# Fused Swin blocks: variance by one matmul, reciprocal root as ln and exp in PSUM, and a new order of the parts on every engine

## The chip, the cores and the metric

One core of one Trainium2 chip runs the whole program. The metric is the device time of one execution in microseconds, as the median of three runs.

## What is computed

An image batch of 8 x 64 channels x 64 x 64 pixels goes through four layers: a non-local attention, a second attention, two Swin blocks and an adaptive 9 x 9 blur. The change touches the Swin blocks alone:

```python
t = layernorm(t, pe_g, pe_b)
for i, shift in enumerate((0, SHIFT)):
    t = _block(t, H, W, shift, mask if shift > 0 else None, ...)

def layernorm(x, g, b, eps=1e-05):
    mu = x.mean(-1, keepdims=True)
    var = ((x - mu) ** 2).mean(-1, keepdims=True)
    return (x - mu) * jax.lax.rsqrt(var + eps) * g + b

def _block(x, ...):                       # windows of 8 x 8 pixels, 8 heads of 8 channels
    h = layernorm(x, n1g, n1b)            # then rolled by the shift, cut in windows
    q, k, v = h @ qw + qb                 # q times HD ** -0.5
    attn = softmax(q @ k.T + bias + mask) # exact: the row's maximum is taken off
    x = shortcut + (attn @ v) @ pw + pb
    h2 = layernorm(x, n2g, n2b)
    return x + (gelu(h2 @ f1w + f1b) @ f2w + f2b)
```

A token's 64 channels lie on 64 partitions, so a mean over channels is a sum over partitions, which only TensorE can do quickly. The first block has three norms for each token (`pe`, `norm1`, `norm2`), the second has two.

## The kernel before

The program runs four stages one behind the other, with barriers between them: `_attention0`, `_attention1`, `_swins`, `_adaptive_blur`. The change lies in `_swins` (lines 831 to 1420), and the three other stages are untouched.

**Tiles.** A chunk is 1024 tokens: two half images' strips of 8 rows, one on partitions 0 to 63, the other on 64 to 127, 512 columns each. An image has 4 chunks in each block. The chunks of the two blocks are interleaved, four by four: image 1 in the first block, image 0 in the second, and so on; 64 chunks in all. `kind(m)` is 0 for a chunk of the first block and 1 for one of the second. A chunk's attention is done in 4 quads `n` of 4 windows each (2 window columns times 2 halves), 256 quads in all.

**Order.** Every engine has its own instruction stream, written out by hand in a loop over `steps()`: a step is one quad, `u` = 0 to 3 is its number in chunk `it`. In the same steps the chunks around it are worked on: chunk `a` = it + 1 is normed and gets its keys, queries and values; `b` = it + 2 gets its first mean; `c` = it - 1 is projected, normed and goes through the first layer and gelu; `f` = it - 2 is finished. The streams are kept together by semaphores alone, so an instruction that waits holds up all that stands behind it on its engine. `early(a, b)` chooses between two orders in step 3.

**The softmax of a quad.** TensorE makes the scores of quad n+1 in the PSUM tile `sp` (L1277), VectorE adds the bias and writes `w_p` (L1144), VectorE takes the maxima (L1151), GpSimd takes them off (L1014), ScalarE makes the exponentials (L1058), TensorE turns them (L1285) back into the one tile `sp`, ScalarE copies them out to `w_pt` (L1064), and TensorE multiplies with the values (L1300). Since there is one `sp`, the scores of quad n+2 wait for the copy of quad n, and the transposes of quad n wait until the bias of quad n+1 has been added. GpSimd also makes the masked keys `w_kb` (L1008) two quads ahead.

**A norm.** The mean by a matmul with `mean_w` (L1244) into a PSUM bank (`lin_a` for `pe` and `norm1`, `lin_c` for `norm2`), `w_xc` = x - mean on VectorE (L1128), its square on ScalarE (L1038), 4 matmuls with two columns each that sum the squares (`square_sums`, L1250), a small ScalarE copy that adds eps (`variance`, L1042), the power -0.5 on GpSimd (`power`, L997), 8 matmuls that spread the result over the channels (`spread`, L1260), the product on VectorE (`normal`, L1132), and scale and bias on ScalarE (`scaled`, L1053). The order on ScalarE has gelu (L1075), whose function lies in another table than the exponential; a table load stands ahead of the gelus and another ahead of the next exponential.

Of the kernel before, what the change touches and what calls it, by code (L numbers as in the profile page):

```python
# [823 lines left out]
def _swins(nc, keep, x_in, w, x_mid, x_out):  # L824
# [30 lines left out]
    with ExitStack() as ctx:  # L855
# [14 lines left out]
        half_w = sb("half_w", [128, 2])  # L870
# [6 lines left out]
        minus_half = sb("minus_half", [128, 2])  # L877
        xc = sb("xc", [128, 2, CH])
        sq = sb("sq", [128, 2, CH])
        var = sb("var", [128, 2, 4, 2])  # L880
        rstd = sb("rstd", [128, 2, 4, 2])
# [36 lines left out]
        loads = [(mean_w, "mean_w"), (half_w, "half_w"), (ident, "ident"), (hmask, "hmask"), (mask, "mask")]  # L918
# [23 lines left out]
        def early(a, b):  # L942

            return a is None or kind(a) == 0 or b is not None and kind(b) == 0
# [46 lines left out]
        def _(e):  # L991
# [3 lines left out]
            def power(st, n):  # L995
                e.wait_ge(norms_done[st], n * 3 + 2)
                e.tensor_tensor(rstd[:, st], var[:, st], minus_half[:].unsqueeze(1).broadcast_to([128, 4, 2]), ALU.pow)\  # L997
                    .then_inc(rs_done[st], 1)

# [17 lines left out]
            for it, u, a, b, c, f in steps():  # L1017
                n = it * NQ + u
                if u != 2 and quad(n + 2):
                    keys(n + 2)  # L1020
                if u == 0 and a is not None and kind(a) == 0:
                    power(0, NORM[a])
                if quad(n + 1):
                    subtract(n + 1)
                if u == 1 and a is not None:
                    power(0, last_norm(a))
                if u == 2 and c is not None:
                    power(1, c)
                if u == 2 and quad(n + 2):
                    keys(n + 2)  # L1030

        @block.scalar
        def _(e):
            e.wait_ge(w_loaded, NLOAD)
# [42 lines left out]
            for it, u, a, b, c, f in steps():  # L1077
                n = it * NQ + u
                has_a, has_c = a is not None, c is not None
                if u == 0 and has_a and kind(a) == 0:  # L1080
                    variance(0, NORM[a])
# [4 lines left out]
                if u == 2 and has_c:  # L1086
                    variance(1, c)
# [6 lines left out]
                if u == 0 and has_c:  # L1094
                    turned(c)
                if u == 0 and has_a and kind(a) == 0:
                    scaled(0, NORM[a], "pe", a)
                if u == 1 and has_c:
                    squares(1, c)
                if u == 1 and has_a:  # L1100
                    variance(0, last_norm(a))
# [4 lines left out]
                if u == 2 and has_c:  # L1106
                    scaled(1, c, "norm2", c)

        @block.vector
        def _(e):  # L1110
            e.memset(minus_half[:], -0.5).then_inc(const_done, 1)
# [14 lines left out]
            def centre(st, n, src):  # L1126
                e.wait_ge(norm_ps[st], n * 3 + 1)
                e.tensor_tensor(xc[:, st], src, lin_c[:] if st else lin_a[:, 0], ALU.subtract).then_inc(normv_done[st], 1)  # L1128

            def normal(st, n):  # L1130
                e.wait_ge(norm_ps[st], n * 3 + 3)
# [65 lines left out]
            for it, u, a, b, c, f in steps():  # L1197
                n = it * NQ + u
                has_a, has_c = a is not None, c is not None
                if quad(n + 1):  # L1200
                    add_bias(n + 1)
                if quad(n + 1) and (u or early(a, b)):
                    maxima(n + 1)
                if u == 0 and f is not None:
                    finished(f)
                if u == 0 and quad(n - 1):
                    outputs(n - 1)
                if u == 0 and not early(a, b) and quad(n + 1):
                    maxima(n + 1)
                if u == 0 and has_a and kind(a) == 0:  # L1210
                    normal(0, NORM[a])
# [11 lines left out]
                if u and quad(n - 1):  # L1223
# [6 lines left out]
                if u == 2 and has_a:  # L1230
                    key_query(a)
# [7 lines left out]
        def _(e):  # L1239
# [6 lines left out]
            def square_sums(st, n):  # L1246
                e.wait_ge(norms_done[st], n * 3 + 1)
                bank = lin_c[:] if st else lin_a[:, 0]
                for a in range(4):
                    ins = e.matmul(bank[:, 2 * a:2 * a + 2], sq[:, st, a * 128:a * 128 + 128], half_w[:],  # L1250
                                   start=True, stop=True)
                ins.then_inc(norm_ps[st], 1)

            def spread(st, n):
                e.wait_ge(rs_done[st], n + 1)
                for a in range(4):
                    for h in range(2):
                        r = slice(64 * h, 64 * h + 64)
                        bank = lin_c[r] if st else lin_a[r, 0]
                        ins = e.matmul(bank[:, a * 128:a * 128 + 128], rstd[:, st, a, h:h + 1].broadcast_to([128, 64]),  # L1260
                                       ident[:], start=True, stop=True)
                ins.then_inc(norm_ps[st], 1)
# [103 lines left out]
            for it, u, a, b, c, f in steps():  # L1366
                n = it * NQ + u
                has_a, has_c = a is not None, c is not None
                if quad(n + 1):
                    scores(n + 1)  # L1370
                if u == 0 and f is not None:
                    second_layer(f)
                if u == 0 and has_a and kind(a) == 0:
                    square_sums(0, NORM[a])
                if u == 3 and has_a and early(a, b):
                    values(a)
                if u == 3 and has_c and early(a, b):
                    hidden(c)
                if quad(n - 1):
                    products(n - 1)  # L1380
# [7 lines left out]
                if u == 2 and has_a:  # L1388
                    spread(0, last_norm(a))
                if u == 2 and has_c:  # L1390
                    square_sums(1, c)
# [4 lines left out]
                if u == 0 and has_a and kind(a) == 0:  # L1396
                    spread(0, NORM[a])
                if u == 1 and has_c:
                    third_mean(c)
                if u == 1 and has_a:  # L1400
                    square_sums(0, last_norm(a))
                if u == 2 and has_a:
                    query_key(a)
                if u == 2 and has_c:
                    spread(1, c)
# [577 lines left out]
```

## Time and profile before

| | us |
|---|---|
| median of 3 runs | 5971.25 (5968.38 to 5976.4) |
| the profiled execution's own time | 5969.57 |
| its span, first to last instruction | 5967.8 |
| first scores' bias to last scores' bias of `_swins` | 3749.64 to 5505.58 |
| TensorE busy | 5511.5 (92%) |
| VectorE, ScalarE, GpSimd busy | 4281.7, 3926.9, 2600.0 |

The Swin stage is some 1.85 ms of the span; it starts at about 3697 us (its weights land at 3714 us) and its last result is made at 5545 us. A start in the rows below is counted from the start of the span. A busy share is that of the whole program. A matmul's end is modelled, so the next start on an engine tells more than an end does.

### The profile page before, as it was taken

To read this page: it belongs to the slowest core of one execution; us is meant where nothing else is said; L and a number is where in the kernel's file an instruction comes from. 1 tells how busy PE (TensorE), PEld (TensorE's weight loads), DVE (VectorE), ACT (ScalarE), POOL (GpSimd) and SP (SyncE) were. 2 spreads that over 40 slices of the span, in tenths; PEclk is the share of its full clock that TensorE was granted. 3 is DMA by queue.
4 is the path that set the end of the run, shared out by engine and by line. 5 is a ranking of instruction groups with operands and counts; after the bars stand their busy time and mean duration, and the time that the engine had idled before them with its cause. 6 is when DMAs were issued, how large, how long until landed. Compare 5 with 4: busy or idle time off the path is not lost. (4 is left out here: it accounts for less than half of the span.)

```text
span 5967.8 us, 106225 instructions
## 1 busy us (share of the span) xinstructions
PE 5511.5 (92%) x42656; PEld 2385.4 (40%) x42656; DVE 4281.7 (72%) x6776; ACT 3926.9 (66%) x4351; POOL 2600.0 (44%) x2260
## 2 busy tenths in 40 slices
PE   6999999999999996999999997899999999998566
PEld 2222222222222222222222222666666666666355
DVE  6666666666666646999999996677777777666477
ACT  4777777777777773776777775456555555555465
POOL 2565666666665661211112211555555555555000
PEclk9999999999999997999999998999999999999688
DMA  1110101010110002011111101011111111111243
GB/s 33 26 26 15 27 17 33 8 33 10 34 26 8 17 10 64 22 33 28 40 39 40 33 15 26 13 21 22 21 20 24 20 22 22 20 22 15 80 125 89
DMA packets 213531, 178.29 MB, mean 30 GB/s; under 512 B 175728, under 2 KB 177648, under 8 KB 203824
## 3 DMA queue, kind: packets, MB, share of 16 engines
q1 hardware_dynamic: 213040, 171.50, 13.6%
q8 instruction: 338, 5.54, 0.4%
q14 instruction: 153, 1.25, 0.1%
HBM read 111.53 MB, written 47.19 MB: 27 GB/s over the span
## 5 line engine op out<-in xcount | busy, mean ns | idle before, releaser
L214 POOL TENSOR_TENSOR a_sum_p<-a_sum_p,a_p 128x512 f32<-128x512 f32 x960 | 1233.1, 1285 | 733.2 <-ACT a_p L265 731.3
L265 ACT ACTIVATE a_p<-a_s_ps 128x1024 f32<-128x1024 f32 x1024 | 1044.2, 1020 | 436.2 <-PE a_s_ps L460 430.4
L714 DVE TENSOR_SCALAR_CACHE_REDUCE a_p<-a_s_ps 128x1024 f32<-128x1024 f32 x1024 | 1212.6, 1222 | 69.3 <-PE a_s_ps L778 39.7
L680 ACT ACTIVATE a_p<-a_p,a_nrow 128x4096 f32<-128x4096 f32 x256 | 949.7, 3710 | 413.2 <-DVE a_nrow L717 413.2
L473 PE MATMUL a_acc<-a_p,a_vt 128*64 128x512 f32 x4096 | 1105.1, 618 | 0.6 <-ACT a_accs L251 0.6
L790 PE MATMUL a_acc<-a_p,a_vs 128*64 128x512 f32 x4096 | 1001.5, 610 | 1.1 <-ACT a_res L687 0.3
L345 DVE TENSOR_SCALAR_CACHE_REDUCE a_srow<-a_s_ps 128x1024 f32<-128x1024 f32 x512 | 626.4, 1223 | 345.8 <-PE a_s_ps L448 345.8
L355 DVE TENSOR_REDUCE a_mparts<-a_s_ps 128x1 f32<-128x1024 f32 x512 | 626.1, 1223 | 240.6 <-PE a_s_ps L448 240.6
L1014 POOL TENSOR_TENSOR w_p<-w_p,w_nmx 128x1024 f32<-128x1024 f32 x256 | 487.2, 1903 | 533.6 <-DVE w_nmx L1151 527.1
L448 PE MATMUL a_s_ps<-a_ks,a_qs 96*128 96x512 f16 x2048 | 627.6, 389 | 17.6 <-DMA a_ks<-a_hb 12.9
L642 POOL TENSOR_TENSOR a_rz<-a_z,a_minus_one 128x1 f32<-128x1 f32 x256 | 141.0, 551 | 1125.6 <-ACT a_p L680 1125.6
L460 PE MATMUL a_s_ps<-a_qs,a_ks 97*128 97x512 f16 x2048 | 621.0, 385 | 2.6 <-DMA a_qs<-a_mrow 2.1
L273 ACT ACTIVATE a_srow<-a_srow,a_zb 128x1024 f32<-128x1024 f32 x512 | 583.2, 1139 | 13.8 <-DVE a_zb L353 13.8
L1144 DVE TENSOR_TENSOR w_p<-w_sp,w_bias 128x1024 f32<-128x1024 f32 x256 | 313.5, 1225 | 212.7 <-PE w_sp L1277 211.9
L460 PEld LDWEIGHTS a_s_ps<-a_qs,a_ks 97*128 97x128 f16 x2048 | 119.0, 98 | 792.7 <-issue 697.7
L790 PEld LDWEIGHTS a_acc<-a_p,a_vs 128*64 128x64 f32 x4096 | 251.5, 137 | 417.6 <-issue 415.4
L778 PE MATMUL a_s_ps<-a_qs,a_ks 32*128 32x512 f16 x2048 | 371.6, 389 | 42.6 <-DMA a_ks<-a_packed 19.9
L1064 ACT ACTIVATE w_pt<-w_sp 128x1024 f32<-128x1024 f32 x256 | 261.0, 1020 | 209.3 <-PE w_sp L1285 208.9
L997 POOL TENSOR_TENSOR w_rstd<-w_var,w_minus_half 128x8 f32<-128x8 f32 x160 | 263.4, 1646 | 283.8 <-ACT w_var L1042 278.4
L473 PEld LDWEIGHTS a_acc<-a_p,a_vt 128*64 128x64 f32 x4096 | 202.7, 134 | 436.2 <-issue 423.4
L778 PEld LDWEIGHTS a_s_ps<-a_qs,a_ks 32*128 32x128 f16 x2048 | 95.3, 91 | 578.0 <-DVE a_p L714 502.5
L1277 PE MATMUL w_sp<-w_kb,w_q 32*64 32x256 f32 x4096 | 280.5, 387 | 41.2 <-ACT w_pt L1064 38.4
(167 smaller groups left out, 7312.0 us busy)
## 6 DMA issues: line engine op xcount, KB each, us to landing
bl_s<-bl_drow SPq DMA_DIRECT2D x8, 2048.0 KB, 7.2
a_xa<-x SPq DMA_DIRECT2D x8, 1024.0 KB, 7.5
a_xr<-x SPq DMA_DIRECT2D x16, 512.0 KB
a_rden<-a_rrow SPq DMA_DIRECT2D x64, 128.0 KB, 2.9
after_attention<-a_res SPq DMA_DIRECT2D x64, 128.0 KB, 2.4
a_xa<-after_attention SPq DMA_DIRECT2D x8, 1024.0 KB, 7.6
a_xr<-after_attention SPq DMA_DIRECT2D x16, 512.0 KB
a_qs<-a_packed SPq DMA_DIRECT2D x32, 256.0 KB, 4.6
```

Source lines behind the costliest of these rows:

```text
L214: e.tensor_tensor(sum_p[:, y], sum_p[:, y], p[:, kt % NP, CH:UQ], ALU.add).then_inc(addp_done, 1)
L265: e.activation(p[:, kt % NP], s_ps[:, slot_b(kt)].rearrange("p a n -> p (a n)"), ACT.Exp).then_inc(exp_done, 1)
L273: e.activation(row, row, ACT.Exp, bias=zb[:, g % 2, t:t + 1], accum_out=zp[:, g % 2, t, c:c + 1])\
L345: e.tensor_scalar(srow[:, (g * ZT + t) % 2, c], piece, 1.0, None, ALU.mult, ALU.max, accum_out=mparts[:, y, t, c:c + 1]).then_inc(max_done, 1)
L355: e.reduce_max(mparts[:, y, t, c:c + 1], piece, AXX).then_inc(max_done, 1)
L448: ins = e.matmul(s_ps[:, slot_a(a), j], qs[0:96, y, q:q + 128], ks[0:96, y, k:k + CH], start=True, stop=True)
L460: ins = e.matmul(s_ps[:, slot_b(kt), j], ks[:, y, kt * 128:kt * 128 + 128], qs[:, y, q + j * CH:q + j * CH + CH], start=True, stop=True)
L473: ins = e.matmul(acc[64 * j:64 * j + 64, :], vt[:, y, kt], p[:, kt % NP, j * CH:j * CH + CH], start=kt == 0, stop=kt == KT - 1)
L680: e.activation(p[:, s], p[:, s], ACT.Exp, bias=nrow[:, s:s + 1], accum_out=z[:, s:s + 1]).then_inc(exp_done, 1)
L714: e.tensor_scalar(p[:, s, c * PW:c * PW + PW], s_ps[:, c % 2].rearrange("p a n -> p (a n)"), 1.0, None, ALU.mult, ALU.max, accum_out=nm[:, ...
L790: ins = e.matmul(acc[64 * h:64 * h + 64, b], vs[:, s], p[:, s, n * CH:n * CH + CH], start=kt == 0, stop=kt == KT - 1)
L1014: e.tensor_tensor(p[:, n % 2].rearrange("p (h m) -> p h m", m=WT), p[:, n % 2].rearrange("p (h m) -> p h m", m=WT), nmx[:, n % 2].unsqueez ...
```

## The change

The two-column sums, the small copy, the power on GpSimd and the spreading matmuls are gone. The squares go through the same matmul with `mean_w` as the values (`square_means`), which leaves the variance on all 64 channels' partitions in the same PSUM bank. ScalarE then makes ln(variance + eps) and exp(-x/2) in place in that bank (`deviation`), both on 128x512, and VectorE multiplies as before. The tiles `var`, `rstd`, `half_w`, `minus_half` go, `eps` comes. A table that has both ln and exp is loaded by hand ahead of the first use and again right behind the gelus of each chunk.

```diff
@@ gpsimd: power() is gone, keys() always stands ahead of subtract()
-                if u != 2 and quad(n + 2):
+                if quad(n + 2):
                     keys(n + 2)
...
@@ scalar
+            e.preload_act_table_set("natural_log_exp_and_others")
...
-            def variance(st, n):
-                e.wait_ge(norm_ps[st], n * 3 + 2)
-                e.activation(var[:, st].rearrange("p a h -> p (a h)"), (lin_c[:] if st else lin_a[:, 0])[:, 0:8],
-                             ACT.Copy, bias=EPS).then_inc(norms_done[st], 1)
+            def deviation(st, n):
+
+                bank = lin_c[:] if st else lin_a[:, 0]
+                e.wait_ge(norm_ps[st], n * 2 + 2)
+                e.activation(bank, bank, ACT.Ln, bias=eps[:]).then_inc(norms_done[st], 1)
+                e.wait_ge(norms_done[st], n * 3 + 2)
+                e.activation(bank, bank, ACT.Exp, scale=-0.5).then_inc(rs_done[st], 1)
...
-                if u == 3 and has_c and early(a, b):
-                    gelu(c)
                 if quad(n):
                     transposed(n)
-                if u == 3 and has_c and not early(a, b):
+                if u == 3 and has_c:
                     gelu(c)
...
+                    e.preload_act_table_set("natural_log_exp_and_others")
+                if u == 0:
+                    if has_a and kind(a) == 0:
+                        deviation(0, NORM[a])
+                    if has_c:
+                        turned(c)
+                    if has_a and kind(a) == 0:
+                        scaled(0, NORM[a], "pe", a)
+                if u == 1 and has_a:
+                    deviation(0, last_norm(a))
+                if u == 2 and has_c:
                     squares(1, c)
+                    deviation(1, c)
+                    scaled(1, c, "norm2", c)
@@ vector
+                if u == 1 and has_a and kind(a) == 0:
+                    normal(0, NORM[a])
+                if u == 2 and has_a:
+                    normal(0, last_norm(a))
                 if quad(n + 1):
                     add_bias(n + 1)
...
+                if u in (0, 2) and quad(n - 1):
+                    outputs(n - 1)
                 if u == 2 and has_a:
-                    normal(0, last_norm(a))
+                    key_query(a)
+                if u == 0 and f is not None:
+                    finished(f)
+                if quad(n + 1):
+                    maxima(n + 1)
@@ tensor
-            def square_sums(st, n):
+            def square_means(st, n):
                 e.wait_ge(norms_done[st], n * 3 + 1)
...
+                mean(st, sq[:, st])
-            def spread(st, n):
...
+                if u == 3 and has_a and early(a, b):
+                    values(a)
+                if quad(n - 1):
+                    products(n - 1)
                 if u == 0 and f is not None:
                     second_layer(f)
...
                 if quad(n):
                     transposes(n)
+                if u == 0 and has_a and kind(a) == 0:
+                    square_means(0, NORM[a])
```

`early` no longer holds when `a` is of the first block and `b` of the second.

**VectorE, from step 1 to step 3 of a chunk with `a` of the second block.** Before (`w_nmx` are the maxima, `w_xn` the product of `normal`, `w_k` and `w_q` are `key_query`):

```order
L1144 TENSOR_TENSOR w_p<-w_sp,w_bias 128x1024
L1151 TENSOR_REDUCE w_nmx<-w_p 128x16
L1132 TENSOR_TENSOR w_xn<-w_xc,w_lin_a 128x512
L1161 RECIPROCAL w_rz<-w_o_ps 128x16
L1163 TENSOR_TENSOR w_o<-w_o_ps,w_rz 128x128
L1181 TENSOR_SCALAR w_k<-w_lin_a,w_cols 128x512
L1184 TENSOR_SCALAR w_q<-w_lin_a,w_cols 128x512
L1132 TENSOR_TENSOR w_xn<-w_xc,w_lin_c 128x512
L1144 TENSOR_TENSOR w_p<-w_sp,w_bias 128x1024
```

and now:

```order
L1118 TENSOR_TENSOR w_xn<-w_xc,w_lin_a 128x512
L1130 TENSOR_TENSOR w_p<-w_sp,w_bias 128x1024
L1147 RECIPROCAL w_rz<-w_o_ps 128x16
L1149 TENSOR_TENSOR w_o<-w_o_ps,w_rz 128x128
L1167 TENSOR_SCALAR w_k<-w_lin_a,w_cols 128x512
L1170 TENSOR_SCALAR w_q<-w_lin_a,w_cols 128x512
L1137 TENSOR_REDUCE w_nmx<-w_p 128x16
L1118 TENSOR_TENSOR w_xn<-w_xc,w_lin_c 128x512
L1130 TENSOR_TENSOR w_p<-w_sp,w_bias 128x1024
```

The product of `norm1` has moved ahead of the bias of the scores, and the maxima of the same scores have moved behind the keys and queries.

**ScalarE, from step 2 to step 0 of a chunk with `a` and `b` of the first block.** Before:

```order
L1058 ACTIVATE w_p<-w_p 128x1024
L1053 ACTIVATE w_h<-w_xn,w_cols 128x512
L1075 ACT_TABLE_LOAD
L1075 ACTIVATE w_g<-w_lin_f,w_cols 128x512 x2
L1064 ACTIVATE w_pt<-w_sp 128x1024
L1038 ACTIVATE w_sq<-w_xc 128x512
L1058 ACT_TABLE_LOAD
L1058 ACTIVATE w_p<-w_p 128x1024
L1042 ACTIVATE w_var<-w_lin_a 128x8
L1064 ACTIVATE w_pt<-w_sp 128x1024
```

and now:

```order
L1029 ACTIVATE w_lin_c<-w_lin_c,w_eps 128x512
L1031 ACTIVATE w_lin_c<-w_lin_c 128x512
L1041 ACTIVATE w_h<-w_xn,w_cols 128x512
L1046 ACTIVATE w_p<-w_p 128x1024
L1052 ACTIVATE w_pt<-w_sp 128x1024
L1063 ACT_TABLE_LOAD
L1063 ACTIVATE w_g<-w_lin_f,w_cols 128x512 x2
L1076 ACT_TABLE_LOAD
L1023 ACTIVATE w_sq<-w_xc 128x512
L1046 ACTIVATE w_p<-w_p 128x1024
L1052 ACTIVATE w_pt<-w_sp 128x1024
```

The copy of the turned exponentials (`w_pt`) has moved ahead of the gelus and their table load. Both table loads, the gelus and a square now stand between it and the next exponential.

**TensorE, steps 1 and 2 of a chunk with `a` of the second block.** Before:

```order
L1250 MATMUL w_lin_a<-w_half_w,w_sq 128x2 x4
L1277 MATMUL w_sp<-w_kb,w_q 64x256 x8
L1300 MATMUL w_o_ps<-w_v,w_pt 64x18 x16
L1260 MATMUL w_lin_a<-w_ident,w_rstd 64x128 x8
L1250 MATMUL w_lin_c<-w_half_w,w_sq 128x2 x4
L1285 MATMUL w_sp<-w_ident,w_p 128x128 x8
L1319 MATMUL w_lin_a<-w_hw,w_wqk 128x512 x2
L1260 MATMUL w_lin_c<-w_ident,w_rstd 64x128 x8
L1277 MATMUL w_sp<-w_kb,w_q 64x256 x8
```

and now:

```order
L1228 MATMUL w_lin_a<-w_sq,w_mean_w 128x512
L1247 MATMUL w_sp<-w_kb,w_q 64x256 x8
L1270 MATMUL w_o_ps<-w_v,w_pt 64x18 x16
L1255 MATMUL w_sp<-w_ident,w_p 128x128 x8
L1289 MATMUL w_lin_a<-w_hw,w_wqk 128x512 x2
L1228 MATMUL w_lin_c<-w_sq,w_mean_w 128x512
L1247 MATMUL w_sp<-w_kb,w_q 64x256 x8
```

The two spreading blocks are gone, and the second sum of squares has moved behind the matmul for keys and queries.

## Rows read from the trace of the kernel before

**Rows 1.** The page, busy time of the engines with shares of the span:

```profile
PE 5511.5 (92%) x42656; PEld 2385.4 (40%) x42656; DVE 4281.7 (72%) x6776; ACT 3926.9 (66%) x4351; POOL 2600.0 (44%) x2260
```

**Rows 2.** Timeline, VectorE, bias of four quads (start, duration, engine, line, operation, idle before):

```profile
4989.10 1.22 DVE L1144 TENSOR_TENSOR w_p<-w_sp,w_bias 128x1024 f32<-128x1024 f32 x1 [0.36 <-PE w_sp L1277]
4995.61 1.22 DVE L1144 TENSOR_TENSOR w_p<-w_sp,w_bias 128x1024 f32<-128x1024 f32 x1 [0.70 <-PE w_sp L1277]
...
5008.76 1.23 DVE L1144 TENSOR_TENSOR w_p<-w_sp,w_bias 128x1024 f32<-128x1024 f32 x1 [1.21 <-PE w_sp L1277]
5017.06 1.23 DVE L1144 TENSOR_TENSOR w_p<-w_sp,w_bias 128x1024 f32<-128x1024 f32 x1 [0.36 <-PE w_sp L1277]
```

**Rows 3.** Timeline, all engines, one chunk with `a` of the second block:

```profile
4887.39 1.09 PE L1285 MATMUL w_sp<-w_ident,w_p 128*128 128x128 f32 x8 [0.40 <-ACT w_p L1058]
...
4887.65 1.21 DVE L1151 TENSOR_REDUCE w_nmx<-w_p 128x16 f32<-128x1024 f32 x1
...
4888.94 1.90 POOL L1014 TENSOR_TENSOR w_p<-w_p,w_nmx 128x1024 f32<-128x1024 f32 x1 [4.59 <-DVE w_nmx L1151]
...
4889.69 1.09 PE L1277 MATMUL w_sp<-w_kb,w_q 32*64 32x256 f32 x16 [0.77 <-ACT w_pt L1064]
...
4894.49 1.02 PE L1244 MATMUL w_lin_c<-w_x,w_mean_w 128*128 128x512 f32 x2
...
4895.35 0.99 PE L1250 MATMUL w_lin_a<-w_half_w,w_sq 128*128 128x2 f32 x8
4895.55 0.69 DVE L1128 TENSOR_TENSOR w_xc<-w_x,w_lin_c 128x512 f32<-128x512 f32 x1 [0.48 <-PE w_lin_c L1244]
...
4897.05 1.65 POOL L997 TENSOR_TENSOR w_rstd<-w_var,w_minus_half 128x8 f32<-128x8 f32 x1 [1.75 <-ACT w_var L1042]
...
4898.75 1.09 PE L1260 MATMUL w_lin_a<-w_ident,w_rstd 128*64 128x128 f32 x16 [0.31 <-POOL w_rstd L997]
...
4900.69 1.07 PE L1285 MATMUL w_sp<-w_ident,w_p 128*128 128x128 f32 x8
...
4901.59 1.88 PE L1319 MATMUL w_lin_a<-w_hw,w_wqk 128*128 128x512 f32 x4
...
4903.52 0.75 DVE L1184 TENSOR_SCALAR w_q<-w_lin_a,w_cols 128x512 f32<-128x512 f32 x1
...
4903.57 1.09 PE L1260 MATMUL w_lin_c<-w_ident,w_rstd 128*64 128x128 f32 x16
...
4904.59 1.09 PE L1277 MATMUL w_sp<-w_kb,w_q 32*64 32x256 f32 x16
...
4905.75 1.23 DVE L1144 TENSOR_TENSOR w_p<-w_sp,w_bias 128x1024 f32<-128x1024 f32 x1 [0.36 <-PE w_sp L1277]
...
4907.12 1.06 PE L1285 MATMUL w_sp<-w_ident,w_p 128*128 128x128 f32 x8 [0.40 <-DVE w_p L1144]
...
4908.23 1.02 ACT L1064 ACTIVATE w_pt<-w_sp 128x1024 f32<-128x1024 f32 x1 [1.98 <-PE w_sp L1285]
...
4909.27 1.28 ACT L1075 ACT_TABLE_LOAD   x1
```

**Rows 4.** Timeline, TensorE, the transposes of the next chunk's first step:

```profile
4914.25 0.98 PE L1285 MATMUL w_sp<-w_ident,w_p 128*128 128x128 f32 x7 [0.40 <-ACT w_p L1058]
```

**Rows 5.** Groups by line, ScalarE on PSUM (count, busy us, mean ns of one):

```profile
L1075 ACT ACTIVATE w_g<-w_lin_f,w_cols 128x512 f32<-128x512 f32 x128 | 81.1, 685 | 15.8 <-PE w_lin_f L1358 15.5
...
L1069 ACT ACTIVATE w_ot<-w_lin_c 128x512 f32<-128x512 f32 x64 | 37.9, 592 | 4.3 <-PE w_lin_c L1335 4.3
```

**Rows 6.** Busy time by window around one fall (columns: stretch, length, busy of PE, PEld, DVE, ACT, POOL, then PEclk):

```profile
4512.30:4515.70 3.40, 3.08 (x61) 2.81 (x57) 3.26 (x4) 0.70 (x2) 2.09 (x2) 0.99 0.03 7
4515.70:4519.10 3.40, 3.40 (x12) 2.39 (x13) 0.29 (x1) 2.20 (x4) 2.77 (x2) 0.51 0.00 0
```

**Rows 7.** Timeline, VectorE, products of norms at the stage's start and end:

```profile
3730.30 0.69 DVE L1132 TENSOR_TENSOR w_xn<-w_xc,w_lin_a 128x512 f32<-128x512 f32 x1 [6.77 <-PE w_lin_a L1260]
...
5537.84 0.69 DVE L1132 TENSOR_TENSOR w_xn<-w_xc,w_lin_c 128x512 f32<-128x512 f32 x1 [6.59 <-PE w_lin_c L1260]
```

More of the change, by code:

```diff
@@ L917, in _swins @@
         kept = lambda m: x if kind(m) else t
-        loads = [(mean_w, "mean_w"), (half_w, "half_w"), (ident, "ident"), (hmask, "hmask"), (mask, "mask")]
+        loads = [(mean_w, "mean_w"), (ident, "ident"), (hmask, "hmask"), (mask, "mask")]
         for i in range(2):
@@ L942, in early @@
         def early(a, b):
-            return a is None or kind(a) == 0 or b is not None and kind(b) == 0
+            return a is None or b is not None and kind(b) == 0
         def steps():
@@ L993, in _ @@
             e.wait_ge(const_done, CONSTS)
[L995 to L998, printed above, removed]
             def keys(n):
@@ L1018, in _ @@
                 n = it * NQ + u
-                if u != 2 and quad(n + 2):
+                if quad(n + 2):
                     keys(n + 2)
-                if u == 0 and a is not None and kind(a) == 0:
-                    power(0, NORM[a])
                 if quad(n + 1):
                     subtract(n + 1)
[L1025 to L1030, printed above, removed]
         @block.scalar
         def _(e):
+            e.preload_act_table_set("natural_log_exp_and_others")
             e.wait_ge(w_loaded, NLOAD)
@@ L1079, in _ @@
                 has_a, has_c = a is not None, c is not None
-                if u == 0 and has_a and kind(a) == 0:
-                    variance(0, NORM[a])
                 if u == 1 and has_a:
@@ L1105, in _ @@
                     exponentials(n + 1)
-                if u == 2 and has_c:
-                    scaled(1, c, "norm2", c)
         @block.vector
         def _(e):
-            e.memset(minus_half[:], -0.5).then_inc(const_done, 1)
+            e.memset(eps[:], EPS).then_inc(const_done, 1)
             e.memset(v[:], 0.0).then_inc(const_done, 1)
@@ L1199, in _ @@
                 has_a, has_c = a is not None, c is not None
+                if u == 1 and has_a and kind(a) == 0:
+                    normal(0, NORM[a])
+                if u == 2 and has_a:
+                    normal(0, last_norm(a))
                 if quad(n + 1):
                     add_bias(n + 1)
[L1202 to L1211, printed above, removed]
                 if u == 1 and has_c:
@@ L1222, in _ @@
                     values(a, 0)
-                if u and quad(n - 1):
+                if u in (1, 3) and quad(n - 1):
                     outputs(n - 1)
@@ L1229, in _ @@
                     centre(1, c, x2[:])
-                if u == 2 and has_a:
-                    key_query(a)
                 if u == 2 and has_c:
@@ L1244, in mean @@
                 e.matmul(lin_c[:] if st else lin_a[:, 0], mean_w[:], src, start=True, stop=True).then_inc(norm_ps[st], 1)
-            def square_sums(st, n):
+            def square_means(st, n):
                 e.wait_ge(norms_done[st], n * 3 + 1)
[L1248 to L1252, printed above, removed]
-            def spread(st, n):
[L1255 to L1262, printed above, removed]
+                mean(st, sq[:, st])
             def scores(n):
@@ L1370, in _ @@
                     scores(n + 1)
+                if u == 3 and has_a and early(a, b):
+                    values(a)
+                if quad(n - 1):
+                    products(n - 1)
                 if u == 0 and f is not None:
                     second_layer(f)
[L1373 to L1376, printed above, removed]
                 if u == 3 and has_c and early(a, b):
                     hidden(c)
-                if quad(n - 1):
-                    products(n - 1)
                 if u == 1 and has_c:
@@ L1387, in _ @@
                         first_mean(a)
[L1388 to L1391, printed above, removed]
                 if quad(n):
                     transposes(n)
+                if u == 0 and has_a and kind(a) == 0:
+                    square_means(0, NORM[a])
                 if u == 0 and has_c:
                     turn_o(c)
-                if u == 0 and has_a and kind(a) == 0:
-                    spread(0, NORM[a])
                 if u == 1 and has_c:
@@ L1404, in _ @@
                 if u == 2 and has_c:
-                    spread(1, c)
+                    square_means(1, c)
                 if u == 3 and has_c and not early(a, b):
```

20 lines of the change are left out of this document (4 added, 16 removed).

## The prediction

> **What bounds the kernel now.** I read the page first, for the engine that could be the bound: TensorE is busy 92% of the span [rows 1], but that is an average over four stages, and only the Swin stage changes. So I read its timeline next, for the period. The bias of a quad's scores comes 6.51 us after that of the quad before it where the second is made in step 0, 13.15 us pass over the two steps after that, and 8.30 us over the last, in step 2: 27.96 us for a chunk whose `a` is of the first block [rows 2]. A chunk with `a` of the second block takes 26.86 us, from the transposes at 4887.39 to those at 4914.25 [rows 3, 4]. Each kind has 32 of the 64 chunks.
>
> Which wait ends last? I followed the second kind round its ring [rows 3]. Transposes of step 0 to scores 2.30 us (the copy lies between), scores to third mean 4.80; then by way of `norm2`'s centre (1.06), its square and the variance (1.50 to the start of the power on GpSimd), the power (1.70 to the spread), a sum of squares (spread to transposes 1.94), keys and queries (0.90 on), the second spread (1.98), scores (1.02), bias (1.16), transposes (1.37), copy (1.11), and from the copy over table load, two gelus, table load and exponential to the next transposes 6.02. From the third mean on that is 19.76. TensorE, VectorE, GpSimd and ScalarE all stand in the ring once; none is full by itself. An edit is worth what it takes out of this ring, not what it takes off an engine.
>
> **The change part by part, against the profiled execution's 5969.57 us.**
>
> *The norm's chain.* Gone are the small copy, the power of 1.65 and the spread of 1.09 [rows 3]. New are a ln with its bias from a column, on 128x512 in PSUM, and an exponential of the same size. No row has them. The nearest are gelu (685 ns, also with a bias column) and the turning copy (592 ns, without) [rows 5]; with the hand-over I take 0.72 and 0.64 us, bounds 0.6 and 0.8 for each. The sum by `mean_w` costs like another mean, 1.06 from start to the consumer's start, and 0.86 to the next matmul [rows 3].
>
> The Trainium skill ("ScalarE: Activation LUTs", section on what a table load costs) gives about 280 + 0.833 N ns for an activation with a pointer bias and 186 + 0.833 N without. By that, as an estimate, the pair would be 0.71 and 0.61 us, which the rows of the gelu and the copy bear out.
>
> *Second kind, from the third mean.* The new order on VectorE puts `norm1`'s product ahead of the bias, and the maxima behind keys and queries. So the ring goes: mean to square mean 0.86, to ln 1.06, ln 0.72, exponential 0.64, product 0.61, bias to transposes 1.37, to keys and queries 0.90, to the start of w_q 1.93 [rows 3], w_q itself 0.67, maxima to GpSimd 1.29, its subtraction 1.93 (1.90 and a hand-over), exponential 1.11 (what is left of 4.98 behind the load at 4909.27, when loads and gelus have had 3.83, is 1.15), transposes to copy 1.11, and the same 6.02 to the next transposes. Sum 20.22, against 19.76: **0.46 us longer**. What left the ring, the power and both spreads, is replaced by the maxima and the subtraction, which stood beside it before: VectorE is idle between `outputs` and w_k and would have had room for the maxima, but it stands in order. The price is paid 32 times: +15 us.
>
> *First kind.* Step 2 gets shorter: keys and queries start 6.16 us behind the third mean by the terms above, the next scores 3.00 later (the keys' GpSimd step, as 4901.59 to 4904.59 [rows 3]), and that stands 9.16 behind the third mean; the scores before stand behind mean and square mean (0.86 and 0.93), at 1.79, so step 2 lasts 7.37 instead of 8.30: -0.93. Step 0 gets longer. On ScalarE the copy now goes ahead of gelus and both loads, with a 0.63 us square as well, so the exponential that the transposes need ends 6.65 us behind the copy. The scores start 1.19 behind the copy (2.30 less 1.11), so the transposes start 5.46 behind the scores. Behind them are square mean, turn and scores, 2.43: step 0 is 7.9 instead of some 6.55, +1.35. Before, the gelus ran ahead of the copy, in time in which ScalarE waited. Net **+0.4 us**, 32 times: +13 us.
>
> *TensorE's work.* It loses a block of about 1.02 for each norm, 160 in all. That is at no price and no gain in the sums above: it turns into waiting. *GpSimd* loses 160 powers, and masked keys now stand ahead of the subtraction; they wait for w_k, which is there before the maxima are, so nothing is held up. The load by hand costs what the automatic one did.
>
> *Start and end.* Where nothing runs beside a norm, its whole chain is bare: VectorE sat idle 6.77 and 6.59 us [rows 7]. With the new terms (square 0.72 and 0.74, then 1.06, 0.72, 0.64) it waits some 3.2. There are two such norms at the start and two at the end: -14 us.
>
> Sum without the clock: 15 + 13 - 14 = **+14 us**.
>
> *The clock.* This is the largest term, and the least certain. In the stage's steady part the granted clock fell from 1.00 to half (2.4 to 1.2 GHz) six times; one is shown [rows 6]. TensorE had been busy for 3.08 of 3.40 us ahead of that fall, but with products of 18 columns, 2-column sums and a wait of 0.32, and only the spread of 1.09 was wide work. Then 3.4 us ran at half speed, which costs up to 1.7 us. The same blocks stand in every chunk, so whether it falls hangs on where they lie in time. In the new order there are emptier places. Between the scores and the transposes of step 2 (3.47 us) stand only scores, narrow products and a wait of 1.5. Between those of step 3 in the second kind (3.93 us) the same with a wait of 2.0. In step 0 of the first kind TensorE waits 2.6 us behind the second layer. So I expect falls not in a tenth of the chunks but about once in each: 56 more, 1.7 each, +95 us. Bounds: none more, and two in each chunk, +200.
>
> The Trainium skill ("TensorE: Matmul & The Clock Gate", section "HAM oscillation") blames idle gaps between matmuls for a fall to the half clock, and wants them short. By that no wait of the new order would lower it, and the time would be that of the first rival; the rows speak against it, since the clock fell behind a wait of 0.32 us.
>
> **Forecast:** 5970 + 14 + 95, and 1.7 for the median over the profiled run, is **6080 us**.
>
> **Rivals.**
>
> *The clock holds.* The ring is longer, but falls stay rare. For it: in 57 of 63 chunks the old stretch of narrow work did no harm. Against it: the waits are new and long. 5985 us.
>
> *The ring gives back what it seems to cost.* If ln and exponential take 0.6 each and the hand-overs less, both kinds stay within 0.2 us of now, and the clock holds: about 5965.
>
> *TensorE was the bound.* It waits only some 1 us of 27.96 in the first kind. If my ring on ScalarE and VectorE is wrong in what it waits for, the 160 spreads come back whole: 160 x 1.02 = 163 us, 5808 us. Against it: the load, gelus and square stand behind the copy in the order, and no engine reorders them. It decides if the transposes of step 0 start less than about 4 us behind their scores.
>
> *Two falls in each chunk.* When a fall slows the transposes or the hidden layer, work that was to fill the next stretch comes late, and the half clock stays or comes again. 5985 + 190 = 6175.
>
> **How the numbers follow.** Forecast 0.45, two falls 0.13, clock holds 0.22, ring unchanged 0.10, TensorE the bound 0.10. A measurement of this kernel can tell about 0.2%, 12 us, from no change. The case in which the clock holds lies on that bound, so 0.14 of it counts as slower and 0.08 as no change; of the unchanged ring 0.08 counts as no change, 0.02 as faster. Faster 0.12, same 0.16, slower 0.72. The range from 5960 to 6165 takes in all but TensorE as the bound and the far part of the two falls, some 0.2.
>
> **What would show it.** In the profile after: ln near 0.69 and exponential near 0.60 us; periods without a fall of 27.3 and 28.4 us; in step 0 of the first kind the transposes 5.4 us behind the scores, released by the exponential; maxima right behind w_q, with idle time of VectorE ahead of w_k; PEclk of the Swin stage well under 1, about 0.9. The prediction is wrong if PEclk stays at 0.98 or more there (then 5985), or if the transposes of step 0 do not wait for ScalarE.

## The result, and the profile after

The changed kernel takes 6028.6 us in the median of 5 runs (6006.7 to 6037.2), the kernel before 5969.0 (5954.6 to 5976.4). The ratio is 1.0095, with a 95% interval of 1.0077 to 1.0114: about 57 us slower. The forecast was 6080 us. The profiled execution took 6013.1 us, 15.5 under the median; that of the kernel before took 5969.6, at its median.

The page, parts 1 and 2 of the kernel after (to be held against [rows 1]; the last line is TensorE's clock in 40 slices of the span):

```profile
PE 5409.7 (90%) x39136; PEld 2168.0 (36%) x39136; DVE 4258.3 (71%) x6776; ACT 4113.0 (68%) x4514; POOL 2340.1 (39%) x2100
...
PEclk9999999999999998999999998999999999999678
```

TensorE lost 102 us of work and GpSimd 260, ScalarE gained 186. None of that is the result, as the engines stand in one ring.

The same ring as in [rows 3], timeline of the kernel after, one chunk with `a` of the second block:

```profile
4892.01 1.10 PE L1255 MATMUL w_sp<-w_ident,w_p 128*128 128x128 f32 x8 [0.94 <-ACT w_p L1046]
...
4899.12 1.02 PE L1228 MATMUL w_lin_c<-w_x,w_mean_w 128*128 128x512 f32 x2
...
4899.98 1.07 PE L1228 MATMUL w_lin_a<-w_sq,w_mean_w 128*128 128x512 f32 x2
...
4901.08 0.66 ACT L1029 ACTIVATE w_lin_a<-w_lin_a,w_eps 128x512 f32<-128x512 f32 x1 [0.30 <-PE w_lin_a L1228]
4901.77 0.58 ACT L1031 ACTIVATE w_lin_a<-w_lin_a 128x512 f32<-128x512 f32 x1
...
4902.39 0.69 DVE L1118 TENSOR_TENSOR w_xn<-w_xc,w_lin_a 128x512 f32<-128x512 f32 x1 [0.98 <-ACT w_lin_a L1031]
...
4904.36 1.06 PE L1255 MATMUL w_sp<-w_ident,w_p 128*128 128x128 f32 x8 [1.25 <-DVE w_p L1130]
...
4905.26 1.88 PE L1289 MATMUL w_lin_a<-w_hw,w_wqk 128*128 128x512 f32 x4
...
4907.18 0.75 DVE L1170 TENSOR_SCALAR w_q<-w_lin_a,w_cols 128x512 f32<-128x512 f32 x1
4907.85 1.21 DVE L1137 TENSOR_REDUCE w_nmx<-w_p 128x16 f32<-128x1024 f32 x1
...
4909.14 1.90 POOL L1006 TENSOR_TENSOR w_p<-w_p,w_nmx 128x1024 f32<-128x1024 f32 x1 [0.95 <-DVE w_nmx L1137]
...
4910.25 0.81 ACT L1041 ACTIVATE w_h<-w_xn,w_cols 128x512 f32<-128x512 f32 x1 [0.76 <-DVE w_xn L1118]
...
4911.07 1.06 ACT L1046 ACTIVATE w_p<-w_p 128x1024 f32<-128x1024 f32 x1
...
4912.18 1.09 PE L1255 MATMUL w_sp<-w_ident,w_p 128*128 128x128 f32 x8 [1.80 <-ACT w_p L1046]
...
4913.31 1.02 ACT L1052 ACTIVATE w_pt<-w_sp 128x1024 f32<-128x1024 f32 x1 [1.18 <-PE w_sp L1255]
```

From the third mean to the copy it is 14.19 us (4899.12 to 4913.31), and to the mean of the next chunk the ring closes at 27.32 us, as two first quads' biases show further on (timeline, VectorE):

```profile
5080.51 1.22 DVE L1130 TENSOR_TENSOR w_p<-w_sp,w_bias 128x1024 f32<-128x1024 f32 x1
...
5107.83 1.22 DVE L1130 TENSOR_TENSOR w_p<-w_sp,w_bias 128x1024 f32<-128x1024 f32 x1
```

Step 3 to step 0 of a chunk of the first kind, timeline, the copy and what stands behind it on ScalarE:

```profile
4742.75 1.02 ACT L1052 ACTIVATE w_pt<-w_sp 128x1024 f32<-128x1024 f32 x1 [1.46 <-PE w_sp L1255]
...
4743.79 1.28 ACT L1063 ACT_TABLE_LOAD   x1
4743.91 1.09 PE L1247 MATMUL w_sp<-w_kb,w_q 32*64 32x256 f32 x16
...
4745.08 1.27 ACT L1063 ACTIVATE w_g<-w_lin_f,w_cols 128x512 f32<-128x512 f32 x2
...
4746.37 1.28 ACT L1076 ACT_TABLE_LOAD   x1
...
4747.66 0.63 ACT L1023 ACTIVATE w_sq<-w_xc 128x512 f32<-128x512 f32 x1
...
4748.20 1.04 ACT L1046 ACTIVATE w_p<-w_p 128x1024 f32<-128x1024 f32 x1
4749.29 1.09 PE L1255 MATMUL w_sp<-w_ident,w_p 128*128 128x128 f32 x8 [1.81 <-ACT w_p L1046]
```

The transposes start 5.38 us behind the scores and wait for ScalarE. The period is 28.10 us where the clock holds (4739.29 to 4767.38 on VectorE's bias).

The clock, windows of 200 us of the kernel after (columns as in [rows 6], then share of the DMA engines and GB/s):

```profile
4000.00:4200.00 200.00, 173.68 (x2246) 104.23 (x2244) 132.70 (x202) 131.96 (x162) 79.34 (x56) 0.94 0.14 20
4800.00:5000.00 200.00, 169.31 (x2310) 102.13 (x2308) 136.29 (x210) 134.64 (x164) 84.08 (x58) 0.99 0.14 20
5300.00:5500.00 200.00, 169.03 (x2222) 102.96 (x2222) 127.98 (x196) 122.93 (x148) 81.47 (x56) 0.93 0.18 19
```

A share of 0.94 is half clock for 24 us of the 200. Over the stage, from the first to the last scores' bias, there are 41 spells at half clock (1.2 GHz instead of 2.4), against 6 before. The same stretch of the stage in the kernel before, then in the kernel after:

```profile
3750.00:5500.00 1750.00, 1639.71 (x23792) 1142.85 (x23788) 1225.08 (x1830) 1006.22 (x1286) 991.43 (x664) 0.99 0.14 20
```

```profile
3750.00:5500.00 1750.00, 1499.49 (x19721) 904.16 (x19720) 1163.34 (x1773) 1149.88 (x1402) 712.49 (x490) 0.96 0.13 20
```

One of the spells, first in windows, then in TensorE's timeline:

```profile
4774.20:4777.60 3.40, 1.29 (x6) 0.41 (x7) 2.52 (x5) 3.11 (x4) 0.02 (x1) 1.00 0.00 0
...
4778.10:4781.50 3.40, 3.40 (x16) 2.09 (x18) 0.00 (x0) 1.59 (x2) 2.38 (x2) 0.57 0.43 61
```

```profile
4774.50 1.08 PE L1333 MATMUL w_lin_f<-w_g,w_w 128*64 128x512 f32 x4 [0.35 <-ACT w_g L1063]
4777.39 1.80 PE L1255 MATMUL w_sp<-w_ident,w_p 128*128 128x128 f32 x8 [1.81 <-ACT w_p L1046]
4778.98 1.91 PE L1228 MATMUL w_lin_a<-w_sq,w_mean_w 128*128 128x512 f32 x2
...
4781.39 1.09 PE L1247 MATMUL w_sp<-w_kb,w_q 32*64 32x256 f32 x16
```

TensorE did 1.29 us of work in 3.40, the clock fell, and from transposes to scores it took 4.00 us where a chunk without a fall takes 2.32 (4749.29 to 4751.61): 1.68 us lost.

How the profiled executions differ can be added up by chunks. Call a chunk's period its time where no fall disturbs it. Over the 61 chunks from the third on (bias of a chunk's first quad to that of the next), the kernel after needs 20.4 us more than the kernel before by its longer periods, and 35.7 us more because its chunks are further above their periods (53.4 us in all, against 17.7 before). It reaches the third chunk 9.2 us earlier and takes 3.4 us less behind the last. That is 43.5 us, the difference of the two spans.

### The profile page after: what moved, and what is told of

It reads as the page before. It is cut to its first block and busy times, and to the rows that moved or that the text cites. A ratio compares the mean times of both kernels' runs of the same rounds, so it can differ in the third digit from the quotient of the medians.

```text
span 6011.3 us, 99187 instructions
## 1 busy us (share of the span) xinstructions
PE 5409.7 (90%) x39136; PEld 2168.0 (36%) x39136; DVE 4258.3 (71%) x6776; ACT 4113.0 (68%) x4514; POOL 2340.1 (39%) x2100
## 3 DMA queue, kind: packets, MB, share of 16 engines
q14 instruction: 153, 1.25, 0.1%
## 5 line engine op out<-in xcount | busy, mean ns | idle before, releaser
L1255 PE MATMUL w_sp<-w_ident,w_p 128*128 128x128 f32 x2048 | 294.8, 291 | 215.4 <-ACT w_p L1046 130.7
L1000 POOL TENSOR_TENSOR w_kb<-w_k,w_hmask 128x512 f32<-128x512 f32 x256 | 266.3, 1041 | 365.3 <-DVE w_k L1167 365.3
L1255 PEld LDWEIGHTS w_sp<-w_ident,w_p 128*128 128x128 f32 x2048 | 240.1, 148 | 335.7 <-ACT w_p L1046 308.3
```

Source lines behind the costliest of these rows:

```text
L1255: ins = e.transpose(sp[:, a // 4, a % 4 * 128:a % 4 * 128 + 128], p[:, n % 2, a * 128:a * 128 + 128], ident[:])
```

## The experiments

The theory had two parts: the ring is longer because of the new order, not because of the new computation; and the new waits empty TensorE so far that its clock falls, which costs more than the ring. The rival: the new computation costs, or the falls are harmless. Ratios are against the kernel before on the same chip.

**The computation alone.** The kernel before, its order kept, with the new norm:

```diff
@@ scalar; power() on gpsimd, spread() on tensor and their calls are gone
             def variance(st, n):
-                e.wait_ge(norm_ps[st], n * 3 + 2)
-                e.activation(var[:, st].rearrange("p a h -> p (a h)"), (lin_c[:] if st else lin_a[:, 0])[:, 0:8],
-                             ACT.Copy, bias=EPS).then_inc(norms_done[st], 1)
+                bank = lin_c[:] if st else lin_a[:, 0]
+                e.wait_ge(norm_ps[st], n * 2 + 2)
+                e.activation(bank, bank, ACT.Ln, bias=eps[:]).then_inc(norms_done[st], 1)
+                e.wait_ge(norms_done[st], n * 3 + 2)
+                e.activation(bank, bank, ACT.Exp, scale=-0.5).then_inc(rs_done[st], 1)
...
+                if u == 3 and has_c:
+                    e.preload_act_table_set("natural_log_exp_and_others")
                 if quad(n + 1):
                     exponentials(n + 1)
@@ tensor, square_sums
+                mean(st, sq[:, st])
```

> The kernel before with the new computation of a norm alone (square mean by one matmul, ln and exponential in PSUM, table with both loaded behind the gelus), each engine's order as it was. Theory: the loss is in the new order, not in the computation. Round the ring from the third mean the power and both spreads go, ln and exponential come; keys and queries start some 0.2 us earlier, so periods of about 26.7 and 27.8 us, -12 us, and -14 us at start and end; some falls of the clock may come since TensorE has 160 blocks less to do, up to +20. 5945 to 5965 us. Rival, the new computation itself is what costs (1.24 us of ScalarE for each norm): periods over 27.3 and 28.1 us, 6000 us or more.

Measured 5937.8 us, ratio 0.9949 (0.9936 to 0.9961), 7 us under what was expected. Timeline, VectorE's bias of three chunks' first quads:

```profile
4670.65 1.22 DVE L1135 TENSOR_TENSOR w_p<-w_sp,w_bias 128x1024 f32<-128x1024 f32 x1 [0.88 <-PE w_sp L1254]
4697.48 1.22 DVE L1135 TENSOR_TENSOR w_p<-w_sp,w_bias 128x1024 f32<-128x1024 f32 x1 [0.88 <-PE w_sp L1254]
4725.30 1.23 DVE L1135 TENSOR_TENSOR w_p<-w_sp,w_bias 128x1024 f32<-128x1024 f32 x1 [0.88 <-PE w_sp L1254]
```

Its periods are 26.84 and 27.82 us, 0.02 and 0.14 shorter than before; there are 7 spells at half clock, and the clock stands at 0.98, 0.99 and 0.96 in the three windows. So the computation is a gain, some 30 us, and the loss of the change lies in the order: 1.5% between the two. The gain did not come from where it was expected. In the profiled execution it is 31.9 us: 4.7 from the periods (12 were expected), 11.7 because the chunks are less far above their periods than in the kernel before (a loss of up to 20 was expected), and 15.5 at the start and end.

**The stretches filled.** TensorE gets matmuls whose results nobody reads, in banks that are free:

```diff
+            def filler(bank, k):
+                for _ in range(k):
+                    e.matmul(bank, mean_w[:], mask[:].rearrange("p v b m -> p (v b m)"), start=True, stop=True)
...
                 if u == 0 and f is not None:
                     second_layer(f)
+                    if has_a and kind(a) == 0:
+                        e.wait_ge(normv_done[0], NORM[a] * 2 + 1)
+                        filler(lin_a[:, 0], 2)
+                if u == 2 and has_c:
+                    e.wait_ge(normv_done[1], c * 2 + 1)
+                    filler(lin_c[:], 1)
+                if u == 3 and has_a and not early(a, b):
+                    e.wait_ge(qk_done, a * 2 + 2)
+                    filler(lin_a[:, 0], 2)
```

> The changed kernel with matmuls of 512 columns that nobody reads added where TensorE waits: two in step 0 of the first kind behind the second layer, one in step 2, two in step 3 of the second kind behind the products; they write banks that are free at the time. Theory: the granted clock falls because these stretches are empty; filled, it stays at 1.00, the periods stay at 27.3 and 28.1, and some 33 falls of 1.7 us are saved: 5970 to 5985 us, mean clock over 0.965. Rival, the falls have another cause or cost nothing: 6010 to 6045 us.

Measured 5963.9 us, ratio 0.9994 (0.9985 to 1.0003), 6 us under what was expected. Windows, VectorE's bias of three chunks' first quads and TensorE's timeline of this kernel:

```profile
4000.00:4200.00 200.00, 190.28 (x2363) 109.28 (x2363) 136.19 (x207) 135.31 (x166) 84.35 (x58) 1.00 0.14 22
```

```profile
3750.00:5500.00 1750.00, 1658.32 (x20707) 954.40 (x20707) 1199.06 (x1825) 1181.65 (x1441) 735.87 (x506) 1.00 0.13 20
```

```profile
4682.01 1.22 DVE L1130 TENSOR_TENSOR w_p<-w_sp,w_bias 128x1024 f32<-128x1024 f32 x1
4709.33 1.22 DVE L1130 TENSOR_TENSOR w_p<-w_sp,w_bias 128x1024 f32<-128x1024 f32 x1
4737.43 1.22 DVE L1130 TENSOR_TENSOR w_p<-w_sp,w_bias 128x1024 f32<-128x1024 f32 x1
```

```profile
4903.87 1.98 PE L1332 MATMUL w_lin_a<-w_mask,w_mean_w 128*128 128x512 f32 x4
4905.73 1.09 PE L1255 MATMUL w_sp<-w_ident,w_p 128*128 128x128 f32 x8
```

The periods are the same 28.10 and 27.32, and the clock stays at 1.00, with one spell in the stage. More work made the kernel 1.0% faster; with the periods unchanged, the gain is the falls that went.

That this kernel stands level with the kernel before does not mean that the longer ring is free. The kernel before has falls too: its chunks are 17.7 us above their periods, those of the filled kernel 0.8. By periods the filled kernel is 20.4 us longer than the kernel before; 7.5 us at the start and 1.9 at the end pay back half of it, and the missing falls of the kernel before more than the rest. Both without falls, the changed kernel would be some 11 us behind.

**Gelus ahead of the copy again**, where the early order holds:

```diff
+                if u == 3 and has_c and early(a, b):
+                    gelu(c)
                 if quad(n):
                     transposed(n)
+                if u == 3 and has_c and not early(a, b):
+                    gelu(c)
                 if u == 3 and has_c:
-                    gelu(c)
                     e.preload_act_table_set("natural_log_exp_and_others")
```

> The changed kernel with one part undone: where the early order holds in step 3, the gelus and their table load stand ahead of the copy again; the load with ln and exp stays behind the copy. Theory: in the first kind the exponential then ends some 1.3 us less far behind the copy plus the gelus' 2.6, so step 0 falls from 8.19 to about 5.5 us while the step before it gets up to 0.9 longer; period 28.1 to about 26.4, the wait of 1.8 us ahead of the transposes of step 0 goes and with it the falls of the clock there. -50 us from the period, up to -25 from falls: 5950 to 5980. Rival, the first kind is held by the chain of norms and keys in steps 1 and 2: period stays within 0.3 us of 28.1, over 6010 us.

Measured 5955.3 us, ratio 0.9980 (0.9968 to 0.9992). Step 0 went from 8.19 to 5.78, the step before it from 5.78 to 6.79, the period from 28.10 to 26.69, where 26.4 was expected. The profiled execution is 65.8 us shorter than that of the changed kernel: 40.9 us by the periods, 20.4 by the falls, which went from 41 to 27, and the rest at the start and end.

**Maxima ahead of keys and queries** in step 2:

```diff
+                if u == 2 and quad(n + 1):
+                    maxima(n + 1)
                 if u == 2 and has_a:
                     key_query(a)
...
-                if quad(n + 1):
+                if u != 2 and quad(n + 1):
                     maxima(n + 1)
```

> The changed kernel with the maxima of step 2 ahead of keys and queries on VectorE, everything else as changed. Theory: the second kind's ring no longer has maxima and subtraction in it, the transposes of step 3 then wait for the bias instead: period 27.32 to about 26.75, the first kind unchanged at 28.1; -18 us, falls may shift by some 20 either way: 5990 to 6020. Rival, the place of the maxima is slack: 27.3 stays, 6029 us.

Measured 6012.8 us, ratio 1.0072 (1.0059 to 1.0085). The time lies inside what was expected, the period does not: 27.20 instead of 26.75. The timeline shows what is late next:

```profile
4915.51 1.90 POOL L1006 TENSOR_TENSOR w_p<-w_p,w_nmx 128x1024 f32<-128x1024 f32 x1
...
4917.60 0.81 ACT L1041 ACTIVATE w_h<-w_xn,w_cols 128x512 f32<-128x512 f32 x1 [0.75 <-DVE w_xn L1118]
4918.32 1.04 ACT L1046 ACTIVATE w_p<-w_p 128x1024 f32<-128x1024 f32 x1
...
4919.42 1.09 PE L1257 MATMUL w_sp<-w_ident,w_p 128*128 128x128 f32 x8 [1.68 <-ACT w_p L1046]
```

The subtraction is done at 4917.41, but the exponential stands behind the scaling of `norm2` on ScalarE. In the changed kernel both ended within 0.02 us of each other (4911.04 and 4911.06), so removing one gave almost nothing.

**Both of them undone**: the scaling of `norm2` also behind the exponentials in the late order.

```diff
-                    scaled(1, c, "norm2", c)
+                    if early(a, b):
+                        scaled(1, c, "norm2", c)
...
                     exponentials(n + 1)
+                if u == 2 and has_c and not early(a, b):
+                    scaled(1, c, "norm2", c)
```

> The changed kernel with the maxima of step 2 ahead of keys and queries, and where the late order holds also the scaling of norm2 behind the exponentials on ScalarE. With the maxima alone the second kind went from 27.32 only to 27.20, since the exponential stood behind the scaling of norm2, which ended at the same time as the subtraction did. Theory: two chains of the same length, both taken away here: the transposes of step 3 wait for the bias, second kind 26.6 to 26.8, first kind 28.1, 5985 to 6005 us. Rival, a third wait holds: 27.1 or more and 6005 to 6030 us.

Measured 5985.9 us, ratio 1.0025 (1.0015 to 1.0036). The second kind is at 26.60, as expected, and its transposes wait for the bias:

```profile
4894.07 1.06 ACT L1046 ACTIVATE w_p<-w_p 128x1024 f32<-128x1024 f32 x1 [0.56 <-POOL w_p L1006]
...
4895.51 1.06 PE L1260 MATMUL w_sp<-w_ident,w_p 128*128 128x128 f32 x8 [1.10 <-DVE w_p L1133]
```

**The product of `norm1` behind the bias** in step 2:

```diff
-                if u == 2 and has_a:
-                    normal(0, last_norm(a))
                 if quad(n + 1):
                     add_bias(n + 1)
+                if u == 2 and has_a:
+                    normal(0, last_norm(a))
```

> The changed kernel with one part undone: in step 2 the product of norm1 stands behind the bias of the scores on VectorE again. Theory: the bias then starts 1.16 us behind the scores instead of behind exponential and product, the transposes of step 2 come up to 1.0 us sooner, the scaling of norm1 about 0.6 later; keys and queries wait for the scaling then and start some 0.45 us earlier. Periods 27.3 and 28.1 to about 26.9 and 27.7, -26 us, and one empty stretch less on TensorE: 5975 to 6005. Rival, the later scaling eats it: periods unchanged, 6020 to 6035.

Measured 5991.2 us, ratio 1.0035 (1.0022 to 1.0047). Without a fall the periods are 27.01 and 27.80, 0.3 less in each kind, not 0.4. In the second kind most chunks take 27.9 and more all the same, since a fall comes with them (38 spells in the stage): the gain in the ring is partly given back by the clock.

**All four undone together** (gelus, maxima, scaling, product), with the new computation kept; the edit is the four diffs above in one kernel:

> The changed kernel with gelus ahead of the copy (first kind), maxima ahead of keys and queries, scaling of norm2 behind the exponentials (late order) and the product of norm1 behind the bias. Theory: the gains add up where they are in different steps: first kind about 26.2, second about 26.4, falls of the clock some 15: 5900 to 5925 us, under the computation alone at 5938. Rival, once these waits are gone TensorE's own blocks and the copy bind and the clock falls as often as before: 5930 to 5950 us.

Measured 5863.9 us, ratio 0.9821 (0.9808 to 0.9835), the best of all and 108 us under the kernel before as it ran beside it (5972.2). Windows, and VectorE's bias of three chunks' first quads:

```profile
4000.00:4200.00 200.00, 178.32 (x2466) 108.66 (x2470) 145.99 (x224) 144.53 (x178) 89.12 (x62) 1.00 0.16 22
4800.00:5000.00 200.00, 179.59 (x2441) 109.14 (x2442) 146.10 (x221) 142.38 (x177) 89.14 (x62) 1.00 0.16 22
```

```profile
4632.64 1.22 DVE L1136 TENSOR_TENSOR w_p<-w_sp,w_bias 128x1024 f32<-128x1024 f32 x1
4658.76 1.22 DVE L1136 TENSOR_TENSOR w_p<-w_sp,w_bias 128x1024 f32<-128x1024 f32 x1
4684.85 1.22 DVE L1136 TENSOR_TENSOR w_p<-w_sp,w_bias 128x1024 f32<-128x1024 f32 x1
```

Both kinds take 26.09 to 26.12 us and the clock fell once. I expected 5900 to 5925 with 15 falls; the periods were near what I had, the falls were not: with shorter waits in every step they nearly ceased. From the computation alone (27.82 and 26.84) the parts of the new order that are left (keys ahead of the subtraction, outputs and `finished` ahead of the maxima in step 0, the places of the squares and of `norm2`'s chain) and fewer falls (1 against 7) are worth about another 74 us, some 70 of them in the periods. Which of these parts gives how much was not tried; they were only ever run together with the four parts undone.

**The same, filled** with one matmul in each of two places:

```diff
+                if u == 2 and has_c:
+                    e.wait_ge(normv_done[1], c * 2 + 1)
+                    filler(lin_c[:], 1)
+                if u == 3 and has_a and not early(a, b):
+                    e.wait_ge(qk_done, a * 2 + 2)
+                    filler(lin_a[:, 0], 1)
```

> The kernel with these four parts undone, and one matmul of 512 columns that nobody reads behind the products in step 2 and, where the late order holds, in step 3. Theory: fills the emptiest stretches, so that the clock hardly falls; the same periods without falls as without the filling, some 15 to 25 us less than it: 5885 to 5910. Rival, the filling itself stands in the way, since the waits are now shorter than its 0.86 us: 5910 to 5935.

Measured 5866.9 us, ratio 0.9829 (0.9816 to 0.9843), no different from the kernel without the filling; both the expected range and its rival's lie higher. There was nothing left to save, and step 2 is 0.10 us longer for the filling.

## Why the prediction came out as it did

The direction and both mechanisms were right; one term, the clock's, was some twice too large. The result, 6028.6 us, lies halfway between the forecast and the rival in which the clock holds (6080 and 5985).

*The norm's chain.* ln took 0.66 us and the exponential 0.58 in the rows above; I had 0.69 and 0.60, and to the next start 0.69 and 0.62 against 0.72 and 0.64.

*Second kind.* I summed 20.22 us from the third mean on, hence a period of 27.32 (7.10 + 20.22). Measured: 27.32. What I missed is that a second chain, by ln, exponential, product and scaling of `norm2`, ended 0.02 us behind the one I followed. It didn't change the sum, but it made the step "undo the maxima" worth 0.12 instead of 0.57.

*First kind.* Forecast 28.4, measured 28.10. Transposes behind scores: 5.46 forecast, 5.38 measured, released by ScalarE's exponential. The three blocks behind them took 2.32, not 2.43, and step 2 came out shorter than 7.37, at 7.27 between its scores. Small errors, all to one side.

*Start and end, and the ring as a whole.* Forecast +14 us without the clock: 28 from the two periods, -14 at start and end. In the profiled executions the periods gave 20.4 and start and end -12.6 (-9.4 in the filled kernel), so +8 to +11. The first kind gave 4 us where 13 were forecast. The second gave 16 where 15 were: the first chunk of each of seven blocks took 26.64 us before, not the 26.86 of the sum. The first bias comes at 3738.78 in the kernel after, against 3749.64.

*The clock.* "56 more, 1.7 each, +95 us" is the term that was mis-sized, in both of its factors. There were 35 more spells in the profiled execution, and they cost 35.7 us more than those of the kernel before. A spell in a chunk of the first kind did mostly cost 1.6 to 1.7 us, but in the second kind one that stood alone in its chunk cost 0.6 to 1.1 (27.94 to 28.39 against 27.32), and two in one chunk 2.4 to 2.6 together. For the median, which is 15.5 us over the profiled execution, some 50 us are left for the clock; filling the stretches saved 1.0%, about 60 us. I had taken one fall per chunk from the number of empty places, without a way to tell how often they fall on the wrong moment, and had taken the places for emptier than they are: the waits in them are 1.25, 1.80 and 1.81 us, where I had 1.5, 2.0 and 2.6. The trace shows how much hangs on where the places lie in time: in blocks of the second kind from 4630 to 4740 us, from 4855 to 4965 and from 5080 to 5190, four chunks in a row have 27.32 and no fall, in three others every chunk of the block has one. The runs' times follow: 6004.9 us of span at a mean clock of 0.960, 6035.3 at 0.953. The sign named for the clock came out between the two cases: PEclk of the stage is 0.96, not about 0.9 and not 0.98 or more.

*The rivals.* TensorE as the bound is out: filling it with more work cost nothing, and the transposes of step 0 do wait for ScalarE. That the clock holds is out by the windows. Two falls in each chunk is out by the count, 41 in 64. That the ring gives back what it seems to cost is out by the periods, 0.14 and 0.46 us longer; the filled kernel comes out at this rival's 5965 us because the falls of the kernel before are gone in it too.

The Trainium skill ("TensorE: Matmul & The Clock Gate", section "HAM oscillation") speaks of idle gaps. Here the clock fell behind a longest wait of 1.81 us in the spell shown, and TensorE never waited longer than 1.97 us in the steady part of the changed kernel's stage; in the kernel before it fell behind a wait of 0.32 us, in a stretch of narrow products and sums with TensorE busy for 3.08 us of 3.40. The measurement decides: a fall does not need waits longer than these. What exactly brings one about stays open.

## What to carry to other kernels

When every engine waits for another in a ring, follow the ring instruction by instruction and price an edit by what it puts into the ring; busy shares say nothing. Look for the second chain that ends at the same moment before expecting anything from removing the first. And where a matmul engine gets new waits, count what it does in the stretch around them: here new waits of up to 2.0 us brought falls of the clock that cost more than the longer ring, and matmuls that nobody reads, put into free banks in the waits, gave that back. Where the kernel that one compares with has falls of its own, take them out of the sum before pricing anything else.

## What the runs showed that I had not expected

More instructions, less time: the fillers took the kernel from 1.0095 to 0.9994 with identical periods. And undoing four places of the order all but ended the falls: 5863.9 us with one spell in the stage, where with one or two of the places undone there were still 27 to 45 spells at half clock.

The ten traces side by side show what went with it. Counted are TensorE's waits of more than 1.6 us from the fourth chunk to the last scores' bias (a wait ends where the next matmul starts), and the spells in the stage:

| kernel | waits over 1.6 us | longest wait, us | spells |
|---|---|---|---|
| before | 0 | 1.21 | 6 |
| computation alone | 0 | 1.2 | 7 |
| changed | 61 | 1.97 | 41 |
| product behind | 61 | 1.8 | 38 |
| maxima ahead | 57 | 1.8 | 45 |
| gelus ahead | 33 | 2.0 | 27 |
| maxima and scaling | 28 | 1.8 | 33 |
| filled | 0 | 0.9 | 1 |
| all four undone | 0 | 1.02 | 1 |
| all four, filled | 0 | 1.0 | 1 |

How much TensorE waits in all does not sort them so: in the chunk of the first kind whose bias starts at 4697.48 us, the kernel with the computation alone waits 3.1 us in all and has 7 spells in its stage; the changed kernel waits 3.4 us in such a chunk and has 41. The filled kernel shows that filling the waits ends the falls; whether it is the length of a single wait that counts or how little work stands around it, no run tells.
